# The zero-padded keys of an attention stage, laid out with the head block outermost

### Which function is being tuned?

```python
def _L0_xattn_ref(v, k, q, wq, bq, wk, bk, wv, bv, wo, bo):   # NUM_HEADS 16, DEPTH 8, B 64, S 64
    qh = _split_heads(q @ wq + bq, B)
    kh = _split_heads(k @ wk + bk, B)
    vh = _split_heads(v @ wv + bv, B)
    logits = jnp.einsum('bhqd,bhkd->bhqk', qh, kh) / jnp.sqrt(jnp.float32(DEPTH))
    weights = jax.nn.softmax(logits, axis=-1)
    attn = jnp.einsum('bhqk,bhkd->bhqd', weights, vh)
    concat = attn.transpose(0, 2, 1, 3).reshape(B, S, D_MODEL)
    return concat @ wo + bo

x = _layernorm(x + _L0_xattn_ref(ctx_1024, ctx_1024, x, ...), axis=-1)
```

### Which lines change?

Kbd's order of dimensions goes from (part, sequence, head block, key) to (head block, part, sequence, key). A head's transfer had 16 runs of 64 values (256 B) a row; it has one run of 1024 values (4 KB) a row. The score matmuls read four runs of 64 values, 4 KB apart, where they read 256 values in a row. VectorE's multiplications write through a permuted view. Bytes, sizes and the number of instructions stay.

```diff
--- before.py
+++ after.py
@@ -603,7 +603,7 @@
 
         self.Vbd = sb("Vbd", [P, self.bufs, BC, H // 2, 2, DH + 1])
         if spread:
-            self.Kbd = sb("Kbd", [P, self.bufs, 2, BC, H // 4, S], F32R)
+            self.Kbd = sb("Kbd", [P, self.bufs, H // 4, 2, BC, S], F32R)
 
         self.Qbd = None if spread else sb("Qbd", [P, 2, BC, 2, S], F32R)
         self.q_zeroed, self.q_ready, self.q_high, self.q_copied = sem("q_zeroed"), sem("q_ready"), sem("q_high"), sem("q_copied")
@@ -744,7 +744,7 @@
             dve.wait_ge(self.k_copied, 1)
         at = slice(2 * pair, 2 * pair + 2)
         for part in range(2):
-            dve.tensor_tensor(Kbd[:, 0, part, at], self.K[:, 0, part, at, None, :].bitcast(F32).to_broadcast([P, 2, H // 4, S]),
+            dve.tensor_tensor(Kbd[:, 0, :, part, at].rearrange("p h b s -> p b h s"), self.K[:, 0, part, at, None, :].bitcast(F32).to_broadcast([P, 2, H // 4, S]),
                               self.own[:, None, :, None].to_broadcast([P, 2, H // 4, S]), ALU.mult).then_inc(self.first_spread, 1)
 
 
@@ -770,7 +770,7 @@
 
         bias, wo, bo, C, K, Vbd = keys.bias, keys.wo, keys.bo, keys.C, keys.K, keys.Vbd
 
-        Kbd = keys.Kbd if keys.spread_early else sb("Kbd", [P, BUFS, 2, BC, H // 4, S], F32R)
+        Kbd = keys.Kbd if keys.spread_early else sb("Kbd", [P, BUFS, H // 4, 2, BC, S], F32R)
         early_q = keys.Qbd is not None
         Qbd = [keys.Qbd if early_q and u == 0 else sb(f"Qbd{u}", [P, 2, BC, 2, S], F32R) for u in range(BUFS)]
         Q = sb("Q", [P, 2, BC, S], F32R) if chunk_count > 1 else None
@@ -824,7 +824,7 @@
                 sp.wait_ge(k_copied, n + 1)
                 for h in range(H):
                     rows = slice(h * DH, (h + 1) * DH)
-                    sp.dma_start(Kbd[rows, u, :, :, h % (H // 4), :].bitcast(F32), K[rows, u].bitcast(F32)).then_inc(k_spread[u], 16)
+                    sp.dma_start(Kbd[rows, u, h % (H // 4)].bitcast(F32), K[rows, u].bitcast(F32)).then_inc(k_spread[u], 16)
 
             if router:
                 router.load(sp, router_w)
@@ -884,7 +884,7 @@
                     for q, k in ((0, 1), (1, 0), (1, 1)):
                         for tile in range(2):
                             rows = slice(tile * P // 2, (tile + 1) * P // 2)
-                            mm = pe.matmul(s_ps[:, tile, columns], Qbd[u][rows, q, at], Kbd[rows, u, k, at],
+                            mm = pe.matmul(s_ps[:, tile, columns], Qbd[u][rows, q, at], Kbd[rows, u, :, k, at],
                                            start=(q == 0), stop=(q == k == 1 and not masked))
                     if masked:
                         for tile in range(2):
```

### Where does the old version spend its time?

How to read it: one execution, slowest core, us unless ns; L and a number is a source line. 1 busy time by engine, 2 the same in 40 slices (tenths; PEclk the granted TensorE clock), 3 DMA queues, 4 the chain that set the end, 5 groups by cost and what they waited for, 6 DMA issues and landing times. The chain is left out here.

```text
span 640.8 us, 11702 instructions; the slowest of 8 cores (631.9 to 640.8 us)
## 1 busy us (share of the span) xinstructions
PE 578.8 (90%) x4732; PEld 405.2 (63%) x4732; DVE 382.6 (60%) x708; ACT 330.8 (52%) x560; POOL 225.8 (35%) x221
## 2 busy tenths in 40 slices
PE   5899999979898898889989989798999998788997
PEld 3677777727775675667756654365468864555774
DVE  2655455658775666575258874799946623524454
ACT  3376777836865675673545616400023525555755
POOL 1435778543331231130014534122263101641653
PEclk9999999978997898795999999899989999989999
DMA  8910000002211211120000005000000000200000
GB/s 217 293 42 2 1 1 0 1 16 44 52 23 31 49 28 34 40 34 1 1 2 1 2 2 199 1 0 1 0 2 4 3 2 4 84 1 0 1 1 16
DMA packets 23172, 19.77 MB, mean 31 GB/s; under 512 B 18448, under 2 KB 20240, under 8 KB 22224
## 3 DMA queue, kind: packets, MB, share of 16 engines
q1 hardware_dynamic: 23120, 19.04, 11.5%
HBM read 15.11 MB, written 0.26 MB: 24 GB/s over the span
## 5 line engine op out<-in xcount | busy, mean ns | idle before, releaser
L1096 DVE TENSOR_REDUCE s_top<-s_s_ps 128x16 f32<-128x1024 f32 x36 | 44.1, 1224 | 51.0 <-PE s_s_ps L887 44.1
L717 POOL CAST s_Qbd<-s_Q 32x512 fp32r<-32x512 f32 x56 | 34.0, 608 | 98.1 <-ACT s_Q L679 95.1
L887 PE MATMUL s_s_ps<-s_Kbd,s_Qbd 64*128 64x256 f32 x432 | 40.8, 326 | 20.9 <-issue 13.7
L1026 ACT ACTIVATE s_E<-s_E 128x1024 f32<-128x1024 f32 x36 | 38.0, 1054 | 31.9 <-DVE s_E L1098 31.8
L887 PEld LDWEIGHTS s_s_ps<-s_Kbd,s_Qbd 64*128 64x128 f32 x432 | 32.9, 213 | 29.4 <-issue 27.1
L917 PEld LDWEIGHTS s_o_ps<-s_Vbd,s_PT 128*64 128x64 f32 x1152 | 38.8, 145 | 18.0 <-issue 12.4
L1098 DVE TENSOR_TENSOR s_E<-s_s_ps,s_top 128x1024 f32<-128x1024 f32 x36 | 44.1, 1224 | 1.2
L1340 POOL TENSOR_TENSOR s_h<-s_u,s_a 128x512 f32<-128x512 f32 x16 | 20.2, 1280 | 68.4 <-ACT s_u L1309 68.4
L917 PE MATMUL s_o_ps<-s_Vbd,s_PT 128*64 128x18 f32 x1152 | 42.4, 217 | 1.5 <-ACT s_PT L1058 1.5
L1058 ACT COPY s_PT<-s_t_ps 128x512 f32<-128x512 f32 x72 | 38.5, 583 | 9.0 <-PE s_t_ps L903 8.4
L903 PE MATMUL s_t_ps<-ident,s_E 128*128 128x128 f32 x288 | 41.7, 291 | 0.0
(11 more groups left out here) (486 smaller groups left out, 1478.5 us busy)
## 6 DMA issues: line engine op xcount, KB each, us to landing
s_Kbd<-s_K SPq DMA_DIRECT2D x112, 32.0 KB
s_C<-in_ctxT SPq DMA_DIRECT2D x9, 256.0 KB, 3.0
others<-in_xT SPq DMA_DIRECT2D x1, 1792.0 KB, 14.0
s_raw_experts<-in_s_gate SPq DMA_DIRECT2D x1, 1280.0 KB, 6.0
s_raw_experts<-in_s_up SPq DMA_DIRECT2D x1, 1280.0 KB, 8.7
s_raw_experts<-in_s_down SPq DMA_DIRECT2D x1, 1280.0 KB, 5.8
s_w_down<-in_s_down SPq DMA_DIRECT2D x1, 1024.0 KB, 8.5
s_raw_experts<-in_s_gate SPq DMA_DIRECT2D x1, 1024.0 KB, 11.2
```

Source lines behind the costliest of these rows:

```text
L717: pool.tensor_copy(Qbd[rows, part, :, i % 2], Q[rows, part].bitcast(F32)).then_inc(placed, 1)
L887: mm = pe.matmul(s_ps[:, tile, columns], Qbd[u][rows, q, at], Kbd[rows, u, k, at], start=(q == 0), stop=(q == k == 1 and not masked))
L1026: act.activation(E[:, pr % 2], E[:, pr % 2], ACT.Exp, scale=DH ** -0.5).then_inc(exp_ready, 1)
L1096: dve.tensor_reduce(top[:, e], s, AX_X, ALU.max).then_inc(top_ready, 1)
```

### How long did it take before?

| | |
|---|---|
| time, median of 3 | 639.19 us (638.13 to 639.74) |
| profiled execution | 642.61 us, span of its slowest core 640.8 us (cores 631.9 to 640.8) |
| busy over the span | PE 578.8 us, VectorE 382.6, ScalarE 330.8, GpSimd 225.8 |
| from 160 to 180 us | PE 18.20 us busy, VectorE 13.95, ScalarE 13.26, GpSimd 4.87; granted TensorE clock 0.91 |
| from 180 to 200 us | PE 17.23 us busy, VectorE 12.78, ScalarE 13.91, GpSimd 6.73; granted TensorE clock 0.90 |
| from 220 to 240 us | PE 19.50 us busy, VectorE 13.00, ScalarE 11.02, GpSimd 4.87; granted TensorE clock 0.83 |
| DMA packets | 23172, of them 18448 under 512 B; 112 transfers of 32 KB write Kbd |

### Did it help?

The edit saved 2.9% of the run time.

The kernel takes 621.84 us (median of 4) where it took 639.34 us; the ratio is 0.9705, 95% interval 0.9648 to 0.9761. The execution profiled took 621.32 us.

What follows compares the result with a forecast made beforehand. The prediction took TensorE to bound the first attention stage, with the chain of issues arriving last at its waits. It summed 13.7 us of waits and 6 us of speed to about 20 us: 619.5 us, range 609 to 631 us.

Steps and rivals of the forecast that it cites:

- The idle time ahead of the scores: First attention stage, 140 to 290 us: TensorE idles 13.7 us in six waits, read as waiting for the transfers writing Kbd.
- 16 issues save 2 to 3 us: SyncE's issues of a chunk's transfers: each no more than 0.57 us instead of 0.76, about what the longest wait needs.
- nearly all of the 13.7 us of waiting goes: TensorE's six waits ahead of score matmuls, up to 2.8 us each, nearly vanish through cheaper issues.
- TensorE loses 1.6 us a wait by running slowly behind it: Matmuls right behind each wait run slowly: about 9 us over six waits, of which about 6 is counted as gain.
- VectorE and ScalarE may hold TensorE up: First attention stage: both some 13 to 14 us busy in 20, so only about 6 of 9 us is counted.
- The scores' four runs 4 KB apart may stream slower: Score matmuls at half rate would add 35 us against 20 gained, giving 654 us; chance of slower 0.05.
- the second term: Speed gain of TensorE's matmuls behind the waits in the first attention stage: about 6 us.
- the first term: Idle time of TensorE ahead of score matmuls in the first attention stage, removed by cheaper issues: 13.7 us.

### Why was the prediction right, and where its parts were not?

The main cause of the gain: each transfer of a head's keys writes one 4 KB run a row where it wrote sixteen of 256 B, which makes the chain of 16 issues and the last landing, on which TensorE waits once a chunk, 1.36 us shorter in the turns compared (10.65 + 1.81 us where it was 11.46 + 2.36 us; some 1.1 us by the medians of all cores), and that turns waits of some 2 us, behind most of which TensorE's matmuls ran at half speed, mostly into waits of some 0.8 us, behind which they keep their full speed. With the long runs taken back and the new layout kept, the kernel is as slow as before (ratio 0.9995, 0.9953 to 1.0037).

- *The idle time ahead of the scores is a wait for the 16 transfers.* Right. With TensorE kept active ahead of it, the trace names the transfers as its releaser; with 12 transfers instead of 16 there was none.
- *A transfer of 8 long runs is issued in no more than the 0.57 us of one with 128 rows of 2 KB, so 16 issues save 2 to 3 us and nearly all of the 13.7 us of waiting goes.* This step failed. It started from 0.76 us an issue, read in one of the two chunks with the slowest issues; most had 0.72 us (11.46 / 16). An issue still took 0.67 us (10.65 / 16) after the change: 16 times fewer runs made it 0.05 us cheaper, 0.81 us over 16. The last landing, for which nothing had been counted, came 0.55 us sooner in the turns compared, and 0.33 us by the medians of all cores and chunks (1.85 us where it was 2.18 us). Waits fell by 7.5 us to 6.2 us, not to nearly none.
- *TensorE loses 1.6 us a wait by running slowly behind it, of which 6 us in all come back.* Right in kind, sized at less than half. On the slowest cores the stage is 22.4 us shorter and only 7.5 us of it is wait, so 14.9 us is speed; on the mean of eight cores it is 18.8 us, 6.7 us of wait and 12.1 us of speed. That split is a subtraction between two traces. Three readings made the term small. The 1.6 us are the two slow groups of matmuls behind one wait, and it was the mildest: there K came 7.6 us behind the scores, behind others up to 9.0 us, and at full speed it is 6.0 us. At the end of the stage TensorE stayed slow for longer still: from 280 to 300 us the granted clock was 0.70, and is 1.00 now. And some 9 us were cut to 6 for VectorE and ScalarE. By experiment: with the transfers as slow as before and TensorE fed with unused matmuls through the wait, the kernel took 626 us (ratio 0.9793, 0.9731 to 0.9855), 13 us less, with a granted clock of 0.99 from 140 to 290 us on its core 3.
- *VectorE and ScalarE may hold TensorE up once the waits are gone.* They did not: with four of the 16 transfers left out no wait for them was left, and the turn was 17.6 us, 0.9 us below that after the change.
- *The scores' four runs 4 KB apart may stream slower.* They don't. Twelve score matmuls take 0.97 us behind the short wait and took 0.97 us at full clock before; VectorE's permuted writes took 682 ns where they took 680.

So the total, 20 us against 17.5 us measured, came out close partly by luck, as two terms were off in opposite ways: 13.7 us of waits where 7.5 us went, and 6 us of speed where 14.9 us came (6.7 and 12.1 us on the mean of the cores). The two are not independent: the speed came back only because the waits got short, and they needn't vanish for it.

The rule of the Trainium skill that bears on the second term is in "TensorE: Matmul & The Clock Gate", section "What's actually happening": the throttled state is the default and activity of the array releases it, so speed is lost by being idle rather than by working. The traces agree: 12 score matmuls took 1.65 us behind an idle wait of 2.17 us and 0.97 us where the same wait was filled with unused matmuls.

On the first term the Trainium skill, "DMA: Bandwidth & Descriptors", section "Why small descriptors are slow (HBM only)", has it that transfers between two places in SBUF escape the penalty that short descriptors have with HBM. This case agrees on the engines' side: with 13440 packets fewer for the same bytes, the main queue's packets took 11.6 to 12.7% of the engines' time over the eight cores, and 11.4 to 11.9% before. What the long runs did bring was 0.05 us an issue and 0.33 to 0.55 us at the last landing; why the issue and the landing are quicker was not tried.

### What carries over to other kernels?

Where one engine waits for a row of small transfers issued one by one, add up the whole loop (data ready, issues, last landing, use, next data ready) from the timeline: its length is the period, and a saving counts once a turn. Look at the durations of TensorE's matmuls behind each wait as well as at the wait: here shorter waits gave back about twice as much in speed as in idle time (14.9 against 7.5 us on the slowest cores, 12.1 against 6.7 us on the mean of eight). If the wait can't be removed, shortening it or filling it with unused matmuls brings much of it back: here 17.5 and 13 us, where the run with four transfers left out, which had no such wait, was some 29 us faster.

### What did the runs show of the hardware that was not expected?

- An issue on SyncE's queue hardly depends on the number of runs: 0.72 us with 8 rows of 16 runs of 256 B, 0.67 us with 8 runs of 4 KB, 0.67 us on average with two of the heads in 2 KB halves (11.98 / 18). Most loads of 128 rows of 2 KB in the same stretch took 0.44 to 0.58 us: 0.44 to 0.46 us on even-numbered cores and 0.55 to 0.58 us on odd ones, with the 16 transfers in front of them alike on all. Why a transfer within SBUF costs more to issue than such a load was not tried.
- Waits of 0.8 to 0.9 us left the score matmuls behind them at 0.97 us. Longer ones varied, so the length of a wait alone does not tell: in the changed kernel a wait of 1.64 us on core 5 was followed by full speed throughout, and so were waits of 2.33 and 2.66 us on core 0 of the kernel with the short runs taken back. Behind 1.68 us the scores still ran at full speed and the matmuls after them were slow, in the changed kernel's slowest core:

```profile
193.63 0.98 PE L887 MATMUL s_s_ps<-s_Kbd,s_Qbd 64*128 64x256 f32 x12 [1.68 <-issue]
194.54 1.55 PE L928 MATMUL s_z<-s_OT,s_wo 128*128 128x512 f32 x2
195.88 1.91 PE L652 MATMUL s_scores_ps<-s_C,s_w_qkvo 128*128 128x512 f32 x2
```

- Two chunks of the changed kernel's slowest core still had such a wait. In the first the scores started 2.63 us behind the end of the issues instead of 1.8 us, and the context load issued right behind them took 1.48 us; in the next the 16 issues took 11.42 us. Seven of the eight cores show the same late start (2.17 to 2.63 us) and slow load (1.10 to 1.53 us). What held them up was not tried. The granted clock of that core was 0.91 from 180 to 220 us, and 1.00 in the stretches around it.
